# A decoder layer's self-attention: the last of eight passes written out behind a loop of seven

## What was changed

On every engine the loop runs 7 times, and the eighth group is written out behind it by the same function with `final` set. There the units of the next group and their maxima, the turns of their row maxima, the scores, exponentials and masked products of steps 40 and 41, the next group's masks and spans, and its loads of q, k and v are not made. The turn at unit 0, which brings the last maxima of the group itself, stays. The closing waits on SP and ACT count less by the same amount. The waits of the written-out group are on constants where those of the loop are on registers.

```diff
--- before.py
+++ after.py
@@ -458,9 +458,12 @@
                 events.append((last - STEPS + EARLY, "high", n))
             events += [(min(ENDS[qb] + 5, STEPS + 1), "out", qb) for qb in range(BPB)]
             events.sort()
-            with sp.Fori(0, ITS) as it:
-                g = (it + 1) % ITS
+            def transfers(it, final):
+
+                g = it + 1
                 for f, kind, c in events:
+                    if final and kind != "out":
+                        continue
                     if kind == "q" or kind == "k":
                         sp.wait_ge(score_ready, it * HPG * STEPS + HPG * (f + 1))
                         carry(sp, sp_carried)
@@ -479,13 +482,17 @@
                         sp.wait_ge(out_ready, it * BPB + c + 2)
                         carry(sp, sp_carried)
                         sp.dma_start(a_rows[it + (BPB - 1) * HG * (it // HG) + c * HG], ao[:, :]).then_inc(stored, 16)
+
+            with sp.Fori(0, ITS - 1) as it:
+                transfers(it, False)
+            transfers(ITS - 1, True)
             sp.wait_ge(stored, 16 * ITS * BPB)
             for c in range(BPB):
-                sp.wait_ge(q_loaded[c], 48 * (ITS + 1))
-                sp.wait_ge(k_loaded[c], 48 * (ITS + 1))
-                sp.wait_ge(qh_loaded[c], 16 * (ITS + 1))
-                sp.wait_ge(kh_loaded[c], 16 * (ITS + 1))
-                sp.wait_ge(v_loaded[c], 16 * (ITS + 1))
+                sp.wait_ge(q_loaded[c], 48 * ITS)
+                sp.wait_ge(k_loaded[c], 48 * ITS)
+                sp.wait_ge(qh_loaded[c], 16 * ITS)
+                sp.wait_ge(kh_loaded[c], 16 * ITS)
+                sp.wait_ge(v_loaded[c], 16 * ITS)
 
         @block.gpsimd
         def _(pool):
@@ -546,12 +553,18 @@
 
             for f in range(2):
                 weigh(0, f)
-            with pool.Fori(0, ITS) as it:
+
+            def group(it, final):
                 for f in range(2, STEPS + 2):
-                    weigh(it, f)
+                    if not final or f < STEPS:
+                        weigh(it, f)
                     if f - 5 in ENDS:
                         divide(it, block_end(f - 5))
                 divide(it, BPB - 1)
+
+            with pool.Fori(0, ITS - 1) as it:
+                group(it, False)
+            group(ITS - 1, True)
 
         @block.vector
         def _(dve):
@@ -639,22 +652,27 @@
             ramps[0] = first_ramps
             plan = {28 + NT * (BPB - 1 - c) + h + 1: (c, h) for c in range(BPB - 1, 0, -1) for h in range(HPG)}
             plan[STEPS + 1] = plan.pop(STEPS)
-            with dve.Fori(0, ITS) as it:
+
+            def group(it, final):
+
                 for f in range(2, STEPS + 2):
-                    if f == 28:
-                        take_spans(it, (it + 1) % ITS * HPG, it + 2)
-                    if f == STEPS:
+                    if f == 28 and not final:
+                        take_spans(it, (it + 1) * HPG, it + 2)
+                    if f == STEPS and not final:
                         dve.wait_ge(masked_last, it * STEPS + STEPS)
                         carry(dve, dve_carried)
                         ramp(it, 0, range(HPG), True)
                     n, later = unit_of(f)
-                    if n == 0 or n - 1 in ENDS:
+                    if n == 0 or (n - 1 in ENDS and not (final and later)):
                         take_turned(rows_before(it + later, n))
-                    weigh(it, f)
+                    if not final or f < STEPS:
+                        weigh(it, f)
                     if f - 3 in ENDS:
                         invert(it, block_end(f - 3), 0)
                     if f - 4 in ENDS:
                         invert(it, block_end(f - 4), 1)
+                    if final and later:
+                        continue
                     reduce_unit(it + later, n)
                     if f in plan:
                         c, h = plan[f]
@@ -665,6 +683,10 @@
                 invert(it, BPB - 1, 0)
                 invert(it, BPB - 1, 1)
 
+            with dve.Fori(0, ITS - 1) as it:
+                group(it, False)
+            group(ITS - 1, True)
+
         @block.scalar
         def _(act):
             act.wait_ge(const_ready, 4)
@@ -698,18 +720,25 @@
             exps(0, 0, range(HPG))
             row_out(1, 1)
             exps(0, 1, range(HPG))
-            with act.Fori(0, ITS) as it:
+
+            def group(it, final):
                 for f in range(2, STEPS + 2):
-                    exps(it, f, (0, 1))
+                    if not final or f < STEPS:
+                        exps(it, f, (0, 1))
                     if f - 2 in ENDS:
                         take(it, block_end(f - 2), 1)
                     n, later = unit_of(f - 1)
-                    if n - 1 in ENDS or n == 0:
+                    if n == 0 or (n - 1 in ENDS and not (final and later)):
                         row_out(rows_before(it + later, n), UNITS[n - 1][0])
-                    exps(it, f, (2, 3))
+                    if not final or f < STEPS:
+                        exps(it, f, (2, 3))
                     if f - 2 in ENDS:
                         take(it, block_end(f - 2), 0)
-            act.wait_ge(mrow_loaded, 16 * (2 + ITS * BPB))
+
+            with act.Fori(0, ITS - 1) as it:
+                group(it, False)
+            group(ITS - 1, True)
+            act.wait_ge(mrow_loaded, 16 * ITS * BPB)
 
         @block.tensor
         def _(pe):
@@ -811,15 +840,24 @@
                     pe.wait_ge(const_ready, 4)
                     scores(0, 0, range(HPG))
             scores(0, 1, range(HPG))
-            with pe.Fori(0, ITS) as it:
+
+            def group(it, final):
+
                 for f in range(2, STEPS + 2):
-                    scores(it, f, (0, 1))
+                    if not final or f < STEPS:
+                        scores(it, f, (0, 1))
                     mix(it, f - 2)
                     n, later = unit_of(f)
-                    if n == 0 or n - 1 in ENDS:
+                    if n == 0 or (n - 1 in ENDS and not (final and later)):
                         turn(rows_before(it + later, n))
-                    scores(it, f, (2, 3))
-                    unit(it + later, n)
+                    if not final or f < STEPS:
+                        scores(it, f, (2, 3))
+                    if not (final and later):
+                        unit(it + later, n)
+
+            with pe.Fori(0, ITS - 1) as it:
+                group(it, False)
+            group(ITS - 1, True)
 
 
 XH, XDH = 8, 128
```

## The program it belongs to

```python
q = (x @ Wq).reshape(B, T, H, DH).transpose(0, 2, 1, 3)   # B=2, T=2048, H=16, DH=32; k, v alike
z = T * sigmoid(x.mean(axis=1) @ span_w + span_b)          # one span for each batch and head
dist = clip(idx[:, None] - idx[None, :], 0.0, None)
scores = where(causal, einsum("bhtd,bhsd->bhts", q, k) / SCALE, NEG_INF)
attn = softmax(scores, axis=-1)
attn = attn * clip((R + z[:, :, None, None] - dist) / R, 0.0, 1.0)   # R = 256
attn = attn / (attn.sum(axis=-1, keepdims=True) + 1e-08)
out = einsum("bhts,bhsd->bhtd", attn, v) ... @ Wo_w + Wo_b
```

## Baseline

| what | value |
|---|---|
| median of 3 runs | 3382.35 us (3378.8 to 3837.4) |
| profiled execution | 3385.04 us, span 3383.3 us |
| busy over the span | PE 3034.2 us (90%), DVE 1907.4 (56%), ACT 1067.1 (32%), POOL 962.4 (28%) |
| granted TensorE clock, whole span | 0.93 |
| first and last unit matmul (line 734) | start at 399.6 and at 1874.5 us |
| first instruction of the next phase | 1888.5 us |
| instruction transfers | 130 packets of 2.13 MB on one queue, 57 of 0.47 MB on another |

### Its profile

One profiled execution on the slowest core, in us unless ns is written; L12 is line 12 of the kernel. 1 busy time (PEld: TensorE's weight loads), 2 busy tenths in 40 slices (PEclk: granted clock), 3 DMA queues, 4 the chain that ended last, 5 costly groups with the idle time before them and its releaser, 6 DMA issues. The chain is left out here.

```text
span 3383.3 us, 56216 instructions
## 1 busy us (share of the span) xinstructions
PE 3034.2 (90%) x19448; PEld 1704.5 (50%) x19448; DVE 1907.4 (56%) x2294; ACT 1067.1 (32%) x2526; POOL 962.4 (28%) x628
## 2 busy tenths in 40 slices
PE   7997799999999999999999669999999777777788
PEld 6886333333333333333333558888888342332345
DVE  4333778788787878787887435555554510000038
ACT  3222244444444444444444223333333101110113
POOL 0000544544444454444444112222222000000013
PEclk9998699999999999999999779999999888887879
DMA  4455413121221212131212411122111669999944
GB/s 150 149 198 189 95 51 74 45 70 51 57 64 51 73 42 61 52 75 46 66 51 57 140 53 63 62 68 71 62 62 62 230 246 420 420 421 420 420 170 163
DMA packets 189156, 450.10 MB, mean 133 GB/s; under 512 B 18206, under 2 KB 54744, under 8 KB 164393
## 3 DMA queue, kind: packets, MB, share of 16 engines
q1 hardware_dynamic: 181929, 436.73, 37.3%
q10 hardware_dynamic: 7040, 10.77, 0.9%
HBM read 363.28 MB, written 83.89 MB: 132 GB/s over the span
## 5 line engine op out<-in xcount | busy, mean ns | idle before, releaser
L681 ACT ACTIVATE B_e<-B_pS 128x512 f32<-128x512 f32 (+3 forms) x1288 | 621.7, 533 | 894.5 <-PE B_pS L775 459.0
L537 POOL TENSOR_TENSOR B_em<-B_e,B_mask 128x1024 f32<-128x1024 f32 (+1 forms) x322 | 675.5, 2099 | 758.5 <-ACT B_e L681 716.5
L594 DVE TENSOR_REDUCE B_mx<-B_pM 128x4 f32<-128x2048 f32 (+1 forms) x320 | 627.3, 1960 | 43.7 <-PE B_pM L734 22.5
L772 PE MATMUL B_pS<-B_qs,B_ks 128*128 128x512 f32 (+3 forms) x1288 | 505.9, 446 | 26.4 <-issue 23.2
L587 DVE SCALAR_TENSOR_TENSOR B_em<-B_mask,B_e 128x1024 f32<-128x1024 f32 (+1 forms) x322 | 352.7, 1096 | 218.8 <-PE B_pN L802 217.1
L772 PEld LDWEIGHTS B_pS<-B_qs,B_ks 128*128 128x128 f32 x1288 | 229.2, 192 | 342.0 <-issue 226.9
L790 PE MATMUL B_pD<-B_e,B_tiny 128*32 128x512 f32 (+3 forms) x2560 | 309.6, 556 | 0.0
L796 PE MATMUL B_pD<-B_em,B_ones 128*32 128x512 f32 (+3 forms) x2560 | 300.1, 541 | 0.0
L802 PE MATMUL B_pN<-B_em,B_v 128*32 128x512 f32 (+3 forms) x2560 | 293.6, 531 | 0.0
L1987 PE MATMUL E_pI<-ring,hT 128*32 128x512 f32 x1024 | 185.3, 817 | 101.1 <-DMA ring<-in_L_ffn_e_W_dram 58.0
L1910 DVE TENSOR_TENSOR E_ug<-E_pT,bT 128x32 f32 x32 | 5.7, 192 | 445.7 <-PE E_pT L1997 445.7
(11 more groups left out here) (286 smaller groups left out, 4846.8 us busy)
## 6 DMA issues: line engine op xcount, KB each, us to landing
ring<-in_L_ffn_e_W_dram SPq DMA_DIRECT2D x128, 1024.0 KB, 21.8
ring<-in_L_ffn_e_Wg_dram SPq DMA_DIRECT2D x64, 1024.0 KB, 23.6
B_qs<-q_hi SPq DMA_DIRECT2D x72, 256.0 KB, 4.6
B_ks<-k_hi SPq DMA_DIRECT2D x72, 256.0 KB, 3.9
A_xin<-in_x_dram SPq DMA_DIRECT2D x10, 1024.0 KB, 13.3
B_kh<-k_hi SPq DMA_DIRECT2D x36, 256.0 KB, 2.7
B_qh<-q_hi SPq DMA_DIRECT2D x36, 256.0 KB, 3.7
B_qs<-q_lo SPq DMA_DIRECT2D x36, 256.0 KB, 4.0
```

Of the source, the lines that this page charges most:

```text
L537: nc.gpsimd.tensor_tensor(em[:, f % SLOTS_EM, DVE_HEADS:, w0:], e[:, f % SLOTS_E, DVE_HEADS:, w0:], mask[:, DVE_HEADS:, u0:u0 + BLK - w0], ...
L594: nc.vector.tensor_reduce(mx[:, :, qt, c], pM[:, :, 0:w], AX.X, ALU.max).then_inc(max_taken, 1)
L681: nc.scalar.activation(e[:, f % SLOTS_E, h, w0:], pS[:, h % SBANKS, w0:], ACT.Exp, scale=SCALE).then_inc(exp_ready, 1)
L772: last = nc.tensor.matmul(pS[:, h % SBANKS, w0:], ks[:, kb // NT, h, kb % NT * P:(kb % NT + 1) * P], qs[:, qb, h, w0:], start=True, stop=( ...
```

## Expected

PE was taken to bound the self-attention. Terms of 3 (units), 10.8 (end) and 0.5 us (last v load) summed to 14.3 us off 3382.35, or 3368 us, range 3360 to 3377; within 2% had 0.97.

## Timing with the edit

The kernel needs nearly the same time, 0.43% less.

The changed kernel took 3365.27 us (median of 6 runs, 3361.89 to 3367.06) against 3380.77 us for the kernel before in the same comparison; one run of before, at 3837.4 us, is far from all others; the median includes it, and the ratio leaves it out. The ratio is 0.9957, with a 95% interval of 0.9946 to 0.9969: 14.5 us less, between 10 and 18 us. The forecast was 3368 us, 14 us less.

What follows compares the result with a forecast made beforehand.

Steps and rivals of the forecast that it cites:

- the units: Full-width steps keep their length without units, as scores wait for ACT; narrow steps and two turns left out give 3 us.
- the end of the self-attention: Behind the last own scores: mixes end at 1867.0, reciprocals start at 1867.8 instead of 1878.56, so 10.8 us earlier.
- two turns: Steps 25 and 33 of the eighth group: leaving out their turns gives something, within 3 us for all with narrow steps.
- The last transfer: End of the phase: the last load of v, issued behind the last store, goes too, giving 0.5 us.
- the last 105 us only: The change acts only from step 21 of the eighth group to the end of self-attention, its last 105 us.
- new straight code: Written-out group: each engine fetches new code once; if that stalls PE by more than the gain, the kernel takes 3395 us.
- The other fear: Thinner steps of the last group: if the granted clock falls there, the kernel ends at 3395 us.

## Looking back

### Why the prediction was right, and where its terms were off

The main cause of the gain is the end of the self-attention. Before, VectorE reached the reciprocals of the last group only behind maxima, masked products and masks for a ninth group that does not exist: they started 8.2 us behind the last mix (the sums of the last step on TensorE), and start 0.7 us behind it now. With this VectorE work alone put back, nothing on TensorE, the reciprocals were 8.4 us later in the trace, counted from the last own scores. The kernel then took 3369.46 us (10 runs) against 3365.27 (6 runs): that is slower, but by 4.2 us only, and where the other half went stays open. What TensorE no longer makes between the last mixes (two steps of scores and units, with ScalarE's exponentials) gave 3.6 us more in the comparison of the traces; the scores and exponentials put back alone cost 3.4. From the last own scores to the reciprocals it was 14.5 us and is 3.4; the forecast had 10.8 us for this, and 11.1 were measured. VectorE was busy for only 56% of the span; what counted was the work that stood ahead of the last chain in its own queue.

That the units (plain scores for the next group's row maxima) would bring little was right as well, and the reason held: in a full-width step they stand in the shadow of ScalarE's exponentials. The pitch is 4.81 us with and without them; without them TensorE waits 0.54 us for ScalarE in their place. With 19 of them put back the last group grew by 1.75 us, not by the 9 to 10 us that they keep TensorE busy. The forecast had 3 us for them, an estimate that was too high. It counted two turns (transposes of the row maxima) left out; only that of step 25 gave anything (TensorE waited 1.1 us there for a maximum), that of step 33 nothing. The two traces differ by 3.4 us from step 21 to the last masked product, but 1.65 of them are a fall of the granted clock in step 26 that only the trace before had.

The last transfer was mis-sized: the forecast put 0.5 us on the load of v for the ninth group, issued behind the last store. From the last division to the next phase it is 1.9 us less in the two traces, and with the load put back alone it was 1.4 more.

The term that was missing is the loop itself. The forecast took the change to act on the last 105 us only, and feared that new straight code must be fetched and may stall TensorE. The traces show the opposite, some 90 us earlier: at the boundary between the last two groups TensorE stood for 3.5 us before, while a block of instructions came in, and did not stand at all when it ran on into the written-out group. The Trainium skill (Runtime: NRT & Kernel Launch, Instruction fetch mechanics) says that prefetch is sequential and that a taken branch whose target is not held forces a fetch before execution goes on. This trace agrees as far as it goes, with 3.5 us of standing, fetched instructions in it, and no such wait on the way into straight code; that TensorE waited for this very fetch is argued from the timing and not shown. With all work kept and only the form changed, the last group took 4.0 us less (the fall of the clock taken off), and the kernel 3377.53 us against 3380.82, with a ratio of 0.9994 whose interval of 0.9985 to 1.0004 also holds 1, no change. The same numbers show that most of the gain is the work left out: with it kept, the written-out kernel was 12.3 us slower than the changed one. The other fear, a granted clock that falls in the thinner steps, did not come true either: none of the four traces without these units has a fall between step 21 and the end of the last mix.

So the terms by the traces are 11.1 us (the end), 1.9 (the transfer), 1.75 (the units) and 4.0 (the form); they overlap by some tenths. As a whole, the last group, from the division that ends the seventh to the one that ends the eighth, went from 186.65 us to 168.88, of which 1.65 are the clock; with the 1.85 us behind the division that makes 18.0 us. The timed ratio gives 14.5 us, with 10 to 18 as its interval. That the forecast of 14.3 came out so near is in part luck: a term of 4 us was not in it, another was 1.3 us too high, a third about 1 us too low. What remains between 18.0 and 14.5 is not settled: the falls of the clock come and go, and the phases behind the self-attention took between 1487.7 and 1494.8 us in these traces, so single microseconds can't be followed into the time.

### What to carry to other kernels

In a software-pipelined loop, look at what the last iteration does for an iteration that doesn't exist, and price it by what stands ahead of the last chain on each engine: here VectorE, busy for 56% of the span, held two thirds of that chain's delay (7.5 of 11.1 us), while 19 matmul units in the shadow of another engine were worth under 2 us. Look at the loop's own boundary too: here TensorE stood for about 3.3 us at each jump back, and writing out one group removed one of these. Leave out a transfer that nobody reads behind the last store: here it held the next phase back by 1.4 us. Whether it would be free ahead of the store was not tried.

### What the runs showed of the hardware beyond that

The jump back of this long loop is not free on TensorE: 7 waits of this kind, 23.2 us in all, stand in the kernel before, 6 with 20.6 us in the one after (TensorE's waits, 390 to 1900 us; columns: us in total, times, longest):

```profile
PE B_pS L772 <- issue: 23.2, 7, 3.6
```

```profile
PE B_pS L801 <- issue: 20.6, 6, 3.6
```

The Trainium skill (Advanced Engine Details and Errata, Control Flow Timing) gives about 51 ns for an unconditional branch; the stand of 3.5 us is some 70 times that, so the branch alone does not account for it.

The largest wait of TensorE in the phase is another one at the same place, and the change removes only the last of its eight: the unit of step 41 waits 3.4 us for VectorE's maximum, behind the masks and products of the next group. Behind this wait the granted clock is at the lower of its two levels, 1.2 GHz (0.50 from 1690 to 1692 us), in the traces before and after alike.

```profile
PE B_pM L734 <- DVE B_mx L594: 27.3, 8, 3.4
```

The granted clock falls from 2.4 to about 1.2 GHz for some 3.5 us in step 26 of some groups and not of others, at the same place, behind a wait of 1.1 us. In the last group (columns: stretch, its length, busy us of the engines, granted clock, DMA share, GB/s), before:

```profile
1798.00:1802.00 4.00, 4.00 (x21) 0.94 (x25) 0.52 (x1) 1.26 (x3) 2.32 (x1) 0.57 0.03 6
```

It cost 1.65 us in this step (6.48 us against 4.82); groups with such a fall took about 186.6 us, those without 185.0. It came in 3 of 8 groups before and in 3 of 8 in the changed kernel. The last group without units had it in none of four traces, but nor had the two written-out ones with units, where the wait of 1.1 us is back, so that this wait brings it on is not shown.
